# Expert rows weighted on ScalarE, joined on GpSimd and added on VectorE; six row buffers in the last stage

**Trace summary.** One profiled execution on the slowest core, in us unless ns is written; L12 is line 12 of the kernel. 1 busy time (PEld: TensorE's weight loads), 2 busy tenths in 40 slices (PEclk: granted clock), 3 DMA queues, 4 the chain that ended last, 5 costly groups with the idle time before them and its releaser, 6 DMA issues.

```text
span 1141.0 us, 24345 instructions
## 1 busy us (share of the span) xinstructions
PE 809.3 (71%) x8244; PEld 484.1 (42%) x8244; DVE 668.9 (59%) x1820; ACT 425.7 (37%) x839; POOL 454.8 (40%) x660
## 2 busy tenths in 40 slices
PE   3756898895979788408888378888889751698820
PEld 1333444443434444204455156666667641354510
DVE  5564898986888893412333245788876542133346
ACT  1004765664666567304333222333333110333310
POOL 5622242745547253472333101155557357233320
PEclk9556998899989889758999567989999565799875
DMA  5897432334133100406995600011100040499745
GB/s 157 123 246 214 135 110 57 112 85 106 61 92 113 37 6 5 150 5 212 352 352 183 234 28 29 29 50 46 38 7 11 2 138 17 133 348 336 276 129 176
DMA packets 132720, 140.91 MB, mean 124 GB/s; under 512 B 20569, under 2 KB 94780, under 8 KB 132624
## 3 DMA queue, kind: packets, MB, share of 16 engines
q1 hardware_dynamic: 124432, 131.50, 38.4%
q0 software_dynamic: 8192, 8.15, 2.4%
HBM read 105.13 MB, written 43.25 MB: 130 GB/s over the span
## 4 chain that ended last, share of the span: by engine, by line
PE 21%; issue 13%; POOL 8%; DMA 7%; DVE 6%; ACT 3%; SPq 1%; POOLq 0%; DVEq 0%; ACTq 0%
PE bank L1555 5%; DMA expert_out<-probs,out_row 3%; PE bank L1540 3%; POOL expert_out L769 3%; POOL bucket L757 3%; PE bank L1328 3%; PE bank L1332 3%; DMA yrows<-expert_out 2%; DVE xres L1216 2%; PE bank L1505 2%; ACT kstk L974 1%; DMA probs<-L_ffn_b 1%; PE bank L1523 1%; PE bank L1323 1%; PE bank L1383 1%
## 5 line engine op out<-in xcount | busy, mean ns | idle before, releaser
L880 ACT ACTIVATE probs<-bank 128x512 f32<-128x512 f32 x320 | 181.2, 594 | 150.4 <-PE bank L1370 149.0
L1110 DVE TENSOR_REDUCE bmax<-bank 128x4 f32<-128x512 f32 x320 | 201.6, 679 | 38.2 <-PE bank L1370 36.9
L757 POOL DMA_INDIRECT bucket<-xn,slot_u x192 | 191.0, 995 | 58.3 <-issue 58.3
L1370 PE MATMUL bank<-qstk,kstk 50*128 50x128 bf16 (+3 forms) x512 | 125.2, 315 | 67.8 <-DVE bmax L1110 31.9
L1370 PE MATMUL bank<-kstk,qstk 48*128 48x512 bf16 (+3 forms) x512 | 133.5, 335 | 19.0 <-DMA kstk<-parts_k 16.5
L1370 PEld LDWEIGHTS bank<-qstk,kstk 50*128 50x128 bf16 x512 | 36.3, 96 | 163.4 <-issue 64.8
L730 POOL TENSOR_TENSOR smean<-st,minus_one 128x4 f32<-128x4 f32 x24 | 4.7, 197 | 228.0 <-DVE st L1050 228.0
L1414 PE MATMUL bank<-probs,vext 128*32 128x512 f32 (+3 forms) x1024 | 94.0, 470 | 0.2
L724 POOL TENSOR_TENSOR pool_scratch<-minus_half 128x1 bf16<-128x1 f32 x90 | 17.2, 192 | 177.8 <-DVE probs L1197 124.4
L769 POOL DMA_INDIRECT expert_out<-probs,out_row x64 | 63.4, 991 | 36.0 <-POOL pool_scratch L724 20.5
L1498 PE MATMUL bank<-ident,xb_s 128*128 128x128 f32 x64 | 21.7, 346 | 78.4 <-DMA probs<-L_ffn_b 78.3
(11 more groups left out here) (208 smaller groups left out, 1838.7 us busy)
## 6 DMA issues: line engine op xcount, KB each, us to landing
w_own<-L_ffn_w SPq DMA_DIRECT2D x64, 512.0 KB, 6.0
qstk<-L_ffn_w SPq DMA_DIRECT2D x32, 512.0 KB, 5.4
kstk<-L_ffn_w SPq DMA_DIRECT2D x32, 512.0 KB, 6.0
yrows<-expert_out SPq DMA_DIRECT2D x17, 768.0 KB, 4.6
expert_out<-zeros SPq DMA_DIRECT2D x9, 768.0 KB, 5.0
qstk<-parts_q SPq DMA_DIRECT2D x32, 192.0 KB, 3.7
kstk<-parts_k SPq DMA_DIRECT2D x32, 192.0 KB, 4.5
bucket<-zeros SPq DMA_DIRECT2D x2, 2112.0 KB, 23.0
```

What stands on the lines that cost most here:

```text
L757: nc.gpsimd.indirect_dma_start(bucket[:, :], bass.IndirectOffsetOnAxis(ap=slot_u[dp][:, j:j + 1], axis=0), xn2[dp][:, t, :], None, bounds_ ...
L880: nc.scalar.activation(probs[:, j, :], SC[:, u % 2, :], ACT.Exp, scale=SCALE) \
L1110: nc.vector.tensor_reduce(bmax[:, at:at + 4], tiles(MX[:, max_bank(k)[0], :]), AX.X, ALU.max) \
L1370: return mm(*operands[n], start=(n == 0), stop=(n == len(operands) - 1), skip_group_check=True)
```

**Timings so far.**

| what | before |
|---|---|
| time, median of 3 runs | 1135.27 us (1132.21 to 1139.07) |
| the profiled execution | 1142.69 us, its span 1141.0 us |
| busy, share of the span | PE 71%, DVE 59%, ACT 37%, POOL 40% |
| row additions, L1216 on DVE, x192 | 54.4 us busy, 347 ns each; 26.6 us idle before them, 23.5 of it ended by the rows' load |
| row loads, x17 | 768 KB each, 4.6 us from issue to landing |
| first and last row addition of stage c | 635.5 and 846.5 us |
| 735 to 830 us (stage c) | PE 78.5 us busy, DVE 76.3, ACT 33.0, POOL 47.2; clock 0.93 |
| 1101 to 1141 us (last stage) | DVE 27.1 us busy, the other engines 0; DMA share 0.59, 179 GB/s |

**Computes.**

```python
x = x + attn_a(layernorm(x))      # 16 heads of 8, rotary, causal softmax
x = x + ffn(layernorm(x))         # mixture of experts
x = x + attn_b(layernorm(x))      # causal linear attention in blocks, 16 heads
x = x + ffn(layernorm(x))         # the same experts again

def ffn(x):                       # E = 64 experts, K = 3 per token, capacity C = 64, D = 128, H = 512
    logits = xf @ gate_w + gate_b
    top_l, top_i = jax.lax.top_k(logits, K)
    gates = jax.nn.softmax(top_l, axis=-1)
    ...                           # pos: place of the token in its expert; valid = pos < C
    h = gelu(einsum('ecd,edh->ech', buf, w1) + b1)
    y = einsum('ech,ehd->ecd', h, w2) + b2
    rows = y[fe, pos] * (gates * valid)
    return zeros.at[tok].add(rows)     # three weighted rows per token
```

**Patch.** In both places ScalarE scales rows 1 and 2 of each token in place by their gates (8 operations a batch), GpSimd adds row 2 to row 1 for the four tiles in one operation, and VectorE scales and adds row 0 as before (4 operations) and then adds the joined rows in one operation. In stage c VectorE's steps become 1 and 8, ScalarE weighs at step 2, and GpSimd joins at the head of its turn. In the last stage the loops are unrolled, and the row buffers become six: the two `yrows` and two slices each of the weight buffers `w1_own` and `w2_own`, which are free by then.

```diff
-C_ROWS = (1, 8, 9)
+C_ROWS = (1, 8)
+FINAL_ROWS = 6
...
+        final_rows = yrows + [flat(t)[:, TB * K * D * n:TB * K * D * (n + 1)].rearrange("p (n d) -> p n d", d=D)
+                              for t in (w1_own[:, :, :, :].rearrange("p r a n -> p (r a) n"),
+                                        w2_own[:, :, :, :, :].rearrange("p r a c n -> p (r a c) n")) for n in range(2)]
...
 # SyncE
-            for b in range(2):
+            for b in range(FINAL_ROWS):
                 load_rows(b, b, final_loaded)
-            with sp.Fori(0, B // 2 - 1) as i:
-                for par in range(2):
-                    store_out(i * 2 + par)
-                    load_rows(i * 2 + (par + 2), par, final_loaded)
-            for b in range(B - 2, B):
+            for b in range(B):
                 store_out(b)
+                if b + FINAL_ROWS < B:
+                    load_rows(b + FINAL_ROWS, b, final_loaded)
...
 # GpSimd
+            def join_rows(rows_, n):
+
+                pool.wait_ge(sc_["rows_weighted"], n + 1)
+                y = rows_[:, :, :].rearrange("p (t k) d -> p t k d", k=K)
+                fence()
+                nc.gpsimd.tensor_tensor(y[:, :, 1, :], y[:, :, 1, :], y[:, :, 2, :], ALU.add) \
+                    .then_inc(sc_["rows_joined"], 1)
+
             def c_body(it, par, on):
                 a, c, d = it, it - 2, it - 3
+                if on[0]:
+                    join_rows(yrows[par], a)
                 if on[3]:
                     norm_factors(0, rc, d)
...
+            for b in range(B):
+                join_rows(final_rows[b % FINAL_ROWS], B + b)
...
 # ScalarE
+            def weigh_rows(rows_, n, tile0):
+
+                for t in range(TB):
+                    for k in range(1, K):
+                        y = rows_[:, t * K + k, :]
+                        last = nc.scalar.activation(y, y, ACT.Copy,
+                                                    scale=flat(gate_tab[n][:, bass.ds(tile0 + t, 1), k:k + 1]))
+                last.then_inc(sc_["rows_weighted"], 1)
...
                 for u in range(H):
+                    if on[0] and u == 2:
+                        act.wait_ge(rows_loaded[par], (a - par + 2) * 8)
+                        weigh_rows(yrows[par], 0, a * TB)
...
+            for b in range(B):
+                act.wait_ge(final_loaded[b % FINAL_ROWS], (b // FINAL_ROWS + 1) * 16)
+                weigh_rows(final_rows[b % FINAL_ROWS], 1, b * TB)
...
 # VectorE
-            def add_rows(n, b, par, k):
+            def add_first(rows_, n, b):
 
                 for t in range(TB):
                     xt = flat(xres[:, bass.ds(b * TB + t, 1), :])
-                    last = stt(xt, yrows[par][:, t * K + k, :], flat(gate_tab[n][:, bass.ds(b * TB + t, 1), k:k + 1]),
+                    last = stt(xt, rows_[:, t * K, :], flat(gate_tab[n][:, bass.ds(b * TB + t, 1), 0:1]),
                                xt, ALU.mult, ALU.add)
                 return last
+
+            def add_joined(rows_, b):
+
+                xt = xres[:, bass.ds(b * TB, TB), :]
+                return tt(xt, xt, rows_[:, :, :].rearrange("p (t k) d -> p t k d", k=K)[:, :, 1, :], ALU.add)
...
-                        if k > 0:
-                            dve.wait_ge(sc_["rows_added"], a * (K - 1) + k)
-                        last = add_rows(0, a, par, k)
-                        if k < K - 1:
-                            last.then_inc(sc_["rows_added"], 1)
+                            add_first(yrows[par], 0, a).then_inc(sc_["rows_added"], 1)
                         else:
-                            link(last)
+                            dve.wait_ge(sc_["rows_added"], a + 1)
+                            dve.wait_ge(sc_["rows_joined"], a + 1)
+                            link(add_joined(yrows[par], a))
                             statistics(1, sc_, a * TB, a).then_inc(sc_["var_ready"], 1)
...
-            def final(b, par):
-                dve.wait_ge(final_loaded[par], (b - par + 2) * 8)
-                for k in range(K - 1):
-                    link(add_rows(1, b, par, k))
-                add_rows(1, b, par, K - 1).then_inc(final_ready, 1)
...
+            for b in range(B):
+                rows_ = final_rows[b % FINAL_ROWS]
+                dve.wait_ge(final_loaded[b % FINAL_ROWS], (b // FINAL_ROWS + 1) * 16)
+                link(add_first(rows_, 1, b))
+                dve.wait_ge(sc_["rows_joined"], B + b + 1)
+                add_joined(rows_, b).then_inc(final_ready, 1)
```

More of the change, by code:

```diff
@@ L389, in build @@
                    "state_ready", "vext_cleared", "var_ready", "factors_ready", "ctx_full",
-                   "ctx_ready", "rows_added", "bias_added")
+                   "ctx_ready", "rows_added", "bias_added", "rows_weighted", "rows_joined")
         sa["stack_loaded"] = [sem(f"stack_loaded_a_{t}") for t in range(2)]
@@ L408, in build @@
         final_ready, out_stored = map(sem, ("final_ready", "out_stored"))
-        rows_loaded, final_loaded = ([sem(f"{s}_{j}") for j in range(2)] for s in ("rows_loaded", "final_loaded"))
+        rows_loaded = [sem(f"rows_loaded_{j}") for j in range(2)]
+        final_loaded = [sem(f"final_loaded_{j}") for j in range(FINAL_ROWS)]
         x_v = x.rearrange("b (t p) d -> p (b t) d", p=P)
@@ L500, in load_rows @@
             def load_rows(b, par, loaded):
-                sp.dma_start(yrows[par][:, :, :].rearrange("p (n k) d -> p n (k d)", k=K),
+                sp.dma_start(final_rows[par][:, :, :].rearrange("p (n k) d -> p n (k d)", k=K),
                              y_v[:, bass.ds(b * TB, TB), :]).then_inc(loaded[par], 16)
```

**Predicted.** VectorE was taken to bound the routing stage, and VectorE's additions plus load waits the last stage, with ScalarE setting its pace after the change. 1135.3 - 7 (routing) - 9.5 (last stage) gave near 1118 us, range 1109 to 1128.

**Effect.** Run time went down by 1.1%.

Over 12 runs of each kernel the time went from 1137.19 us (1132.21 to 1160.19) to 1129.72 us (1118.50 to 1145.87). The ratio is 0.9885, 95% interval 0.9848 to 0.9921, some 13 us less. The ratio is taken from the fast runs of each kernel alone, while the two medians are over all twelve and lie only 7.5 us apart. So the stages inside each trace say more than whole times.

The account below looks back on a forecast made before the run.

Parts of the forecast that it names:

- Routing stage, forecast 7 us less: Routing stage after the second attention: VectorE's 2.42 us of row additions become 0.69, 1.7 us less a batch, 7 us expected.
- ScalarE and GpSimd have room in the routing stage: Routing stage: ScalarE's scalings, about 3.2 us, fit its 4.58 us idle; GpSimd's 1.3 us addition ends by 777, before use at 781.
- Last stage, forecast 9.5 us less: Last stage: six buffers end loads' waits for stores, then ScalarE sets the pace; end about 1131.5 instead of 1141.0 us.
- the fear that six queued loads would share the DMA engines: Last stage: first batch lands 8 us or more later; with routing-stage chain costs, about 1139 us; slower given 0.04.
- ScalarE's term: Last stage: eight scalings take 3.2 us a batch, 26 us for eight batches, setting the pace.
- VectorE's term: Last stage: VectorE's additions take 1.14 + 0.7 us a batch, less than ScalarE's 3.2.

**Why the prediction was half right.**

The main cause of the measured gain is the six row buffers of the last stage. With them and the unrolled loop, VectorE still adding all rows, that stage took 34.6 us where it had taken 44.9; with the three engines as well it took 31.6, and with the three engines but two buffers 47.7. Before, a buffer was loaded again only when its batch had been added and the store of that batch issued, and VectorE stood still for the load, 7.8 us in all after the first batch. These waits are gone; another 2.4 us of the 10.3 are gaps between VectorE's groups that went with the loop. The last stage as changed with the old routing stage has a time ratio of 0.9872 to the kernel before, the whole change 0.9885; the new routing stage with the old last stage has 1.0004 (0.9937 to 1.0072).

- **The time.** Forecast was 1118 us, range 1109 to 1128, from 1135.3. The ratio of 0.9885 takes 1135.3 to 1122, inside the range; the median of the twelve runs, 1129.7, is above it. The direction was right. Of the 16.5 us forecast some 13 came by the ratio, from one term instead of two: nothing where 7 were forecast and 13.3 where 9.5 were. That the sum lies in the range is in part luck, as the two misses have opposite signs.
- **Routing stage, forecast 7 us less: this step failed.** It said that VectorE works almost without a gap from the residual add to the choice of experts, so that 1.7 us less work is 1.7 us less a turn. The trace of the kernel before already showed the gap: at 786.58 us VectorE waited 0.29 us for TensorE's state product (the matmuls `bank<-vext,cossin`). I had read the busy time and passed over the short wait, which is what tells who is last. After the change the wait there is 2.03 us, so the 1.74 us saved became waiting. With TensorE's clock held at full speed by added products, turns take 30.1 to 30.5 us with the old and with the new rows, and the stage 320.1 us in both. The chain that ends last goes from k's projection over ScalarE's copies and normalisation to TensorE's transposes, logits and state product, and no row addition is in it.
- **ScalarE and GpSimd have room in the routing stage: right.** The eight scalings ran from 811.49 to 813.92 us, and k's copies after them still waited 2.26 us for TensorE; the join was done at 815.4, ahead of its use at 821.1.
- **Routing stage in the profiled execution.** It took 13.1 us more than before, which no one should read as the price of the change. Three of its turns had TensorE at the half clock for 13 us or longer and took 35.6 to 36.7 us, against 31.6 to 32.5 in the execution of the kernel before. Such a turn also came once in the 20 full turns of four traces with the old routing stage, and in 5 of 10 with the new one. Whether the change makes them likelier is open: the timed ratio of 1.0004 leaves room for 0.7% either way.
- **Last stage, forecast 9.5 us less: mechanism right, size off.** It fell by 13.3. The loads did land in turn, the first 4.55 us after its issue, so the fear that six queued loads would share the DMA engines did not come true. ScalarE's term was mis-sized: eight scalings were taken as 3.2 us from four normalisations in 1.65, and took 2.4. So ScalarE does not set the pace, VectorE does, with 2.8 us a batch. Eight batches took 24.2 us (1108.54 to 1132.71) and not 28.
- **VectorE's term was too small.** It was 1.14 + 0.7 us a batch and came to 2.8, because its four additions take 2.14 us where one of them starts while GpSimd's join runs.

**What to carry to other kernels.**

To shorten an engine's work, first look at its shortest waits in that stretch: a wait of 0.3 us on another engine says that the other one ends last, and that what is saved ahead of it will turn into that wait, unless the other engine's own chain runs through the work saved. Where a load waits until its buffer's last batch has been added, add buffers before sharing the arithmetic: here six buffers and the unrolled loop gave 10.3 us (7.8 of them waits for loads), the sharing 3.0 on top, and with two buffers the stage with the sharing took 2.8 us more than before. When executions of one kernel differ by 27 us, compare stages at the same granted clock, or hold the clock up in both kernels.

**What the runs showed of the hardware.**

**GpSimd holds up VectorE.** In the last stage four additions take 1.14 us, and 2.14 us where one of them starts while GpSimd's join (1.25 to 1.75 us) runs. The answer on `xres` in the last stage after (op xcount: duration ns min/median/max, first and last start, forms) has it in one instruction:

```profile
L1248 DVE SCALAR_TENSOR_TENSOR xres<-yrows,gate_tab,xres x16: 338/347/1355, 1108.5 to 1131.6; 128x128 f32<-128x128 f32 x16
```

One addition takes 1.36 us instead of 0.34, and those after it run at their usual 340 ns. ScalarE, busy all the while, does not do this: the first four, at 1108.54, ran beside it in 1.14 us. VectorE's own addition of the joined rows is held as well: at 1120.94, 0.29 us behind the start of a join, it took 1.64 us instead of 0.69. It goes the other way too: a fence of GpSimd took 0.74 us at 1127.46 beside VectorE's join, where 0.19 is usual. The Trainium skill, "SBUF — State Buffer", section "SBUF: two separate sides", says that a VectorE operation with two SBUF inputs and a GpSimd operation that reads SBUF exclude one another for a whole instruction, the first to start having the port; the 1355 ns beside a join of 1.37 us agree with that.

**The clock.** In or just behind the 4 us of each turn in which TensorE idles, the granted clock fell from 1.00 to 0.50, from 2.4 to 1.2 GHz. In the turns looked at it was back after 3 to 7 us, in the long ones after 13 to 17, though TensorE was busy in between (in one long turn of the changed kernel, 4.00 of the 4 us from 772, at 0.50). The Trainium skill, "TensorE: Matmul & The Clock Gate", section "What's actually happening", says that "the default state is throttled, and activity releases the throttle"; that products of no use kept it at 1.00 in every full turn agrees. In the kernel with the old stage c they took that stage from 339.6 to 320.1 us, more than the whole change had gained. Why the clock came back so late in some turns, no run here tells.
